# Weight set-up, group matrix, first loads and image ends moved in a four-stage kernel on one core

## The chip, the cores and the metric

The kernel runs on one core of a Trainium2 chip. A core has five engines that work side by side and wait for each other through semaphores: TensorE (PE, matrix products), VectorE (DVE), ScalarE (ACT), GpSimd (POOL) and SyncE (SP, which here only issues DMAs). Sixteen DMA engines move data; SP's transfers are one queue (q1) and ScalarE's another (q10). The metric is device microseconds of one execution, as the median of several.

## The reference

The input x is 4 images of 128 x 128 pixels with 128 channels, f32. Four layers follow, each on the group-normalised x (32 groups of 4 channels, over the whole image) and each added to x:

```python
x = x + L0(_gn(x))   # two 7x7 depthwise convolutions, sigmoid gates, softplus, 8 scan steps, @ W_out + b_out
x = x + L1(_gn(x))   # triangle product
x = x + L2(_gn(x))   # LSTM of 128 steps over the image rows
x = x + L3(_gn(x))   # row by row: new = row + relu(conv1d(previous row, 9 taps))
...
def _L1_conv_ref(x, Wa1, ba1, Wa2, ba2, Wb1, bb1, Wb2, bb2, ln2_g, ln2_b, Wg, bg, Wz, bz):
    a = sigmoid((x @ Wa1 + ba1) * (x @ Wa2 + ba2))
    b = sigmoid((x @ Wb1 + bb1) * (x @ Wb2 + bb2))
    g = sigmoid(x @ Wg + bg)
    z = einsum('bikc,bkjc->bijc', a, b)
    return g * (_ln(z, ln2_g, ln2_b) @ Wz + bz)
```

z has 16 channels; its layer norm runs over these. Each group norm needs a mean and a variance per image and group, so no layer can begin before the one ahead of it has finished an image's statistics, and the kernel lets each stage begin when the stage ahead is done altogether.

## The kernel before

Five stages stand one behind the other, with a barrier of all engines between them, as each ends in a block of its own: depthwise (0 to about 492 us) and mix (496 to 785) make layer 0, triangle (785 to 1270) layer 1, LSTM (1270 to 2077) layer 2, rowconv (2077 to the end) layer 3. Within a block each engine has one program, in order; what it waits for is written by hand as semaphore counts. Precise products are made of f16 pairs: a value's high half (`xh`, `gh`, ...) and its low half (`xl`, `gl`, ...), three products for one.

**Depthwise** goes over 32 quads of 4 channels. For quad q, GpSimd's `norm(q)` (L609) scales the loaded input dw_xq into dw_xe, with four instructions, one per image. SP's `turned(q)` (L568) then copies the upper half of dw_xe to the lower partitions of dw_xo. TensorE multiplies both with the taps dw_vt (L633). dw_xe, dw_xo and dw_vt have two buffers each. `norm(q)` waits until TensorE has finished quad q - 2, and so does the load of the taps of quad q (L557). SP's program for each q is: `turned(q + 1)`, the input load for q + 11 (L553), sometimes a store of coefficients, and the taps for q + 2.

**Mix** goes over 64 tiles, each of 1 MB loaded by SP (mix_hin, mix_xin) and 0.5 MB stored from ScalarE's queue (mix_xo). ScalarE splits off the high half (L304), VectorE the low one (L367), TensorE multiplies, ScalarE adds the bias and VectorE takes statistics (L374). Into this are woven the weights of the triangle, held in the object `tri`: SP loads one of 29 small pieces behind each of the tiles 8 to 36, GpSimd makes constants at the start of the stage, and VectorE makes the weights in eight parts, behind tiles 39 to 46 (`tri_weights`, L423 to L449).

**Each norm.** `group_norm_coefficients` opens triangle, LSTM and rowconv with a block of its own. GpSimd makes a 128 x 128 group matrix there (`group_matrix`, L59 to L67), TensorE multiplies the moments with it (L109), VectorE and ScalarE make scale and shift. Functions passed in put other first work into the same block, such as `first_loads` on SP. In LSTM these are the first x tile, four recurrent weights, four biases (0.5 KB each) and three loads of 1 MB: the first residual tile, the second x tile and the second residual tile.

**Triangle** goes image by image, 32 tiles of 4 rows each, four tiles in one pass of a loop. ScalarE's `hi(b, i, k)` makes high half and f32 copy of two tiles (L1225, L1228), GpSimd's `low` the low half (L1055). TensorE makes the gate product of a tile and its projections, which ScalarE and VectorE turn into a and b for the whole image. Then `triangle(b)` turns b, makes z (L1108), and the end of the image begins: VectorE's `normalise(b)` centres z in two halves (L1385, L1386), ScalarE squares (L1285), VectorE sums and makes the variance, ScalarE the root (L1289), VectorE the reciprocal and one Newton step (L1397 to L1401) and four multiplies (L1405), one for each quarter. TensorE transposes the quarters (L1195), ScalarE makes the high halves (L1294) and VectorE the low ones (L1413). Only then come the outer products with Wz: `outer(b, i, tt)` gives one tile of the output. They are worked off in the loop over the next image: VectorE multiplies with the gate into tri_xo (L1328, a leave), GpSimd adds the residual tri_xr (L1064), SP stores. GpSimd's program there is, for tt = 0 to 3: a `low` for the tile two ahead, then the `add` of tile tt. After the last image a loop of its own works off the outer products (L1311 on ScalarE, L1097 on GpSimd, L1458 on VectorE).

## Time and profile before

| | |
|---|---|
| median of 3 runs | 2696.62 us (2696.32 to 2697.82) |
| the profiled execution | 2701.29 us |
| its span in the profile | 2699.6 us |
| granted TensorE clock, mean | 0.96 |
| busy share of the span | TensorE 88%, VectorE 70%, ScalarE 61%, GpSimd 38% |

The profile is one execution; times in it are microseconds from the start of the span. A row of the timeline has the start, the duration, the engine, the line of the kernel, the operation, what it writes and reads, a count if several alike stand together, and in brackets how long the engine was idle before it and what ended that. SPq and ACTq rows are the issuing of a DMA, not its transfer. In the table of windows the numbers are the busy us of TensorE's products, its weight loads (PEld), VectorE, ScalarE and GpSimd, each with the number of instructions, then the granted clock (PEclk, 1.00 is full speed), the mean busy share of the 16 DMA engines and what they moved.

### The profile page before, as it was taken

The numbers are of one execution on the slowest core, as the hardware profiler recorded it, in microseconds if no ns is written. First come the engines' busy times: TensorE is split into PE (matmuls) and PEld (weight loads), VectorE is DVE, ScalarE is ACT, GpSimd is POOL, SyncE is SP. The second block draws the span as 40 slices with busy tenths as digits, with TensorE's granted clock in tenths as the row PEclk, the third lists the DMA queues.
The fourth block names the chain that finished last, engine by engine and source line by source line (L and its number), as shares of the span: only waits on it lengthen the run. The fifth ranks groups of instructions, "written<-read, shape, count | busy, mean of one in ns | idle before, by whom it ended". The sixth has DMA issues, their size and how long they took to land. (4 is left out here: it accounts for less than half of the span.)

```text
span 2699.6 us, 49480 instructions
## 1 busy us (share of the span) xinstructions
PE 2382.5 (88%) x16234; PEld 1651.2 (61%) x16234; DVE 1880.1 (70%) x3582; ACT 1645.1 (61%) x3083; POOL 1024.0 (38%) x1056
## 2 busy tenths in 40 slices
PE   4999999677767767763999999999996999999999
PEld 1333333233235555542888888888885888888887
DVE  6667656566666667678577667766776777777777
ACT  2676666555567867763777777777875333333333
POOL 1222221000024857658433433334332444444444
PEclk9999999799988989988999999999998999999999
DMA  8888855799973857658333333333333232323231
GB/s 288 243 247 233 245 149 158 247 368 371 352 247 101 281 178 264 217 180 275 131 110 124 140 140 124 111 138 140 138 109 114 100 118 101 117 101 117 103 118 55
DMA packets 282795, 478.75 MB, mean 177 GB/s; under 512 B 15826, under 2 KB 149474, under 8 KB 268386
## 3 DMA queue, kind: packets, MB, share of 16 engines
q1 hardware_dynamic: 148770, 410.49, 43.5%
q10 hardware_dynamic: 133952, 67.38, 9.0%
q8 instruction: 35, 0.57, 0.1%
q14 instruction: 38, 0.31, 0.0%
HBM read 291.16 MB, written 167.77 MB: 170 GB/s over the span
## 5 line engine op out<-in xcount | busy, mean ns | idle before, releaser
L1600 PE MATMUL lstm_z<-lstm_hs,lstm_wr 128*128 128x256 f32 x2048 | 486.6, 381 | 4.2 <-DVE lstm_hs L1723 3.2
L1600 PEld LDWEIGHTS lstm_z<-lstm_hs,lstm_wr 128*128 128x128 f32 x2048 | 370.6, 191 | 47.9 <-DVE lstm_hs L1723 3.9
L1762 POOL TENSOR_TENSOR lstm_xl<-lstm_xn,lstm_xh 128x512 f16<-128x512 f32 x128 | 177.3, 1386 | 449.5 <-ACT lstm_xh L1654 449.5
L1644 ACT ACTIVATE lstm_z<-lstm_z,lstm_bias 128x256 f32<-128x256 f32 x768 | 320.1, 442 | 24.7 <-PE lstm_z L1600 8.0
L1690 DVE TENSOR_TENSOR lstm_prod<-lstm_z,lstm_cell_gate 128x512 f32<-128x512 f32 x256 | 177.1, 692 | 210.6 <-ACT lstm_cell_gate L1644 210.6
L1594 PE MATMUL lstm_z<-lstm_xh,lstm_wh 128*128 128x256 f16 x1024 | 280.1, 274 | 9.8 <-DVE lstm_wl L162 9.8
L1594 PE MATMUL lstm_z<-lstm_xl,lstm_wh 128*128 128x256 f16 x1024 | 280.0, 273 | 0.0
L1594 PE MATMUL lstm_z<-lstm_xh,lstm_wl 128*128 128x256 f16 x1024 | 279.9, 273 | 0.0
L633 PE MATMUL dw_gate<-dw_xe,dw_vt 128*64 128x512 f32 x512 | 242.5, 596 | 25.7 <-DMA dw_xo<-dw_xe 22.0
L633 PE MATMUL dw_gate<-dw_xo,dw_vt 128*64 128x512 f32 x512 | 242.6, 596 | 0.0
L609 POOL TENSOR_SCALAR dw_xe<-dw_xq,dw_coef 128x576 f32<-128x576 f32 x128 | 109.5, 870 | 349.5 <-PE dw_val L633 334.2
L633 PE MATMUL dw_val<-dw_xe,dw_vt 128*64 128x512 f32 x512 | 241.6, 594 | 0.0
L633 PE MATMUL dw_val<-dw_xo,dw_vt 128*64 128x512 f32 x512 | 241.5, 594 | 0.0
L1938 ACT ACTIVATE rc_pair_hi<-rc_pair 128x256 f16<-128x256 f32 x128 | 53.3, 417 | 249.8 <-POOL rc_pair L2007 249.8
L1670 ACT ACTIVATE lstm_tanh_c<-lstm_cell_gate 128x256 f32<-128x256 f32 x256 | 106.7, 417 | 140.8 <-DVE lstm_cell_gate L1696 136.0
L1055 POOL TENSOR_TENSOR tri_xl<-tri_xn,tri_xh 128x512 f32 (+1 forms) x128 | 151.6, 1191 | 107.1 <-ACT tri_xn L1228 86.6
L633 PEld LDWEIGHTS dw_gate<-dw_xe,dw_vt 128*64 128x64 f32 x512 | 69.5, 137 | 170.7 <-issue 162.7
L784 DVE SCALAR_TENSOR_TENSOR dw_bt<-dw_val,dw_bt 128x512 f32<-128x512 f32 x128 | 86.2, 689 | 123.3 <-PE dw_val L633 106.7
L2004 POOL TENSOR_TENSOR rc_even_lo<-rc_new,rc_even_hi 128x256 f16<-128x256 f32 x128 | 86.5, 676 | 205.1 <-ACT rc_even_hi L1936 205.1
L633 PEld LDWEIGHTS dw_val<-dw_xe,dw_vt 128*64 128x64 f32 x512 | 70.0, 137 | 147.8 <-issue 147.8
L1901 PE MATMUL rc_conv_even<-rc_even_hi,rc_wh 128*128 128x256 f16 x635 | 149.4, 277 | 7.7 <-ACT rc_even_hi L1936 7.1
L1902 PE MATMUL rc_conv_even<-rc_even_hi,rc_wl 128*128 128x256 f16 x635 | 148.1, 275 | 0.0
(287 smaller groups left out, 6592.2 us busy)
## 6 DMA issues: line engine op xcount, KB each, us to landing
dw_xq<-in_x_quads_dram SPq DMA_DIRECT2D x32, 1152.0 KB, 8.7
tri_xin<-x SPq DMA_DIRECT2D x72, 512.0 KB, 3.8
hf<-dw_bt ACTq DMA_DIRECT2D x64, 512.0 KB, 4.5
mix_hin<-hf SPq DMA_DIRECT2D x64, 512.0 KB, 5.9
mix_xin<-in_x_mix_dram SPq DMA_DIRECT2D x64, 512.0 KB, 7.0
lstm_xin<-x SPq DMA_DIRECT2D x32, 1024.0 KB, 8.6
lstm_xres<-x SPq DMA_DIRECT2D x32, 1024.0 KB, 7.0
x<-lstm_xout SPq DMA_DIRECT2D x32, 1024.0 KB, 5.0
```

What stands on the lines that cost most here:

```text
L609: nc.gpsimd.tensor_scalar(xe[:, q % 2, :, b, :, :].rearrange("p c r k -> p c (r k)"), xq[:, q % RING, b, :, :, :].rearrange("p c r k -> p ...
L633: last = nc.tensor.matmul(ps[u][half, :], vt[:, s, u, dc, kern, :], tile[:, s, u, :, :, dc:dc + SK].rearrange("p b r k -> p (b r) k"), sta ...
L1055: nc.gpsimd.tensor_tensor(plane_tile(xl, i, tt), halves_of(xn[:, tt, :]), plane_tile(xh, i, tt), ALU.subtract).then_inc(lo_done, 1)
L1594: nc.tensor.matmul(z[q][r % 2][:, g * N:(g + 1) * N], a[:, w, :], b, start=(g % 2 == 0 and p == 0), stop=False, skip_group_check=True)
L1600: return nc.tensor.matmul(z[q][r % 2][:, g * N:(g + 1) * N], wr[:, GATE_W[g], :], hs[:, q, :], start=False, stop=True, skip_group_check=True)
L1644: return nc.scalar.activation(out, z[q][s][:, g * N:(g + 1) * N], fn, bias=bc[:, GATE_W[g]:GATE_W[g] + 1], scale=DESCALE)
L1670: nc.scalar.activation(tc[:, q, :], cg[:, q, 0, :], ACT.Tanh).then_inc(tc_ready[q], 1)
L1690: nc.vector.tensor_tensor(prod[:, q, :, :].rearrange("c a n -> c (a n)"), z[q][s][:, 0:2 * N], cg[:, q, :, :].rearrange("c a n -> c (a n)" ...
L1762: nc.gpsimd.tensor_tensor(xl[:, k, b, :], xn[:, b, :], xh[:, k, b, :], ALU.subtract).then_inc(xl_done, 1)
L1901: nc.tensor.matmul(ps, wh[:, w, :], hi[:, :, i:i + cols], start=(i == 0), stop=False)
L1902: nc.tensor.matmul(ps, wl[:, w, :], hi[:, :, i:i + cols], start=False, stop=False)
L2004: nc.gpsimd.tensor_tensor(inner(el), new[:, s, :, :, 0], inner(eh), ALU.subtract).then_inc(even_lo, 1)
```

## The change

The triangle's 29 loads and LSTM's four bias loads move into depthwise: SP issues two of these 33 behind the taps load of each quad from the third on. The constants (behind `norm(4)`) and the weights (nine parts, behind `norm(19)` to `norm(27)`) are made there by GpSimd, and mix has none of it. One group matrix is made by GpSimd at the very start, kept, and handed to the three norms. LSTM's three 1 MB loads are issued in the block behind that of the norm. In the triangle `hi(b + 1, 0, 1)` is called at the end of image b behind `hi(b + 1, 0, 0)`, ahead of the squares; the gate products of the next image's first two tiles stand behind the z products; `normalise` makes variance, root, reciprocal and Newton step for each half of the rows; and `outer(b, 0, tt)` waits for the low half of quarter tt alone.

```diff
-                group_matrix(nc, pool, group_ready, g)
...
-                pe.wait_ge(group_ready, 3)
...
-                    if 0 <= t - 2 * DEPTH < len(tri_loads):
-                        dst, src = tri_loads[t - 2 * DEPTH]
-                        sp.dma_start(dst, src).then_inc(tri_in, 16)
-                    if t == NP - 4:
-                        sp.wait_ge(tri_step, 3)
-                        sp.dma_start(tri.pbias[0:1, :, :], bh[:, :, :]).then_inc(tri_moved, 16)
-                        sp.dma_start(tri.pbias[1:2, :, :], bl[:, :, :]).then_inc(tri_moved, 16)
-                sp.wait_ge(tri_moved, 32)
...
-                    if 0 <= t - (2 * DEPTH + len(tri_loads) + 2) < 8:
-                        tri_weights(t - (2 * DEPTH + len(tri_loads) + 2))
-                    elif t % (TILES // 2) == 4 and t > TILES // 2:
+                    if t % (TILES // 2) == 4 and t > TILES // 2:
...
+        for k in range(4):
+            tri_loads.append((lstm_bias[:, k:k + 1], biases[k].rearrange("a h -> h a")))
...
                     if q + 2 < QUADS:
                         sp.wait_ge(val_done, GROUP * (q + 1))
                         load_v(q + 2)
+                    for dst, src in tri_loads[2 * (q - 2):2 * (q - 1)] if q >= 2 else ():
+                        sp.dma_start(dst, src).then_inc(tri_in, 16)
+                    if q == QUADS - 3:
+                        sp.wait_ge(tri_step, 3)
+                        sp.dma_start(tri.pbias[0:1, :, :], bh[:, :, :]).then_inc(tri_moved, 16)
+                        sp.dma_start(tri.pbias[1:2, :, :], bl[:, :, :]).then_inc(tri_moved, 16)
+                sp.wait_ge(tri_moved, 32)
...
+                def tri_weights(part):
+
+                    if part == 0:
+                        pool.wait_ge(tri_in, 16 * len(tri_loads))
+                        nc.gpsimd.tensor_scalar(b32[:, :, :], b32[:, :, :], SW, None, ALU.mult)
+                        nc.gpsimd.tensor_scalar(g32[:, :], g32[:, :], SW, None, ALU.mult)
+                        nc.gpsimd.tensor_scalar(p32[:, :, :], p32[:, :, :], SW, None, ALU.mult)
+                        nc.gpsimd.tensor_scalar(wz_rep[:, :], wz_rep[:, :], SW, None, ALU.mult).then_inc(tri_step, 1)
+                    elif part == 1:
+                        pool.wait_ge(tri_step, 1)
+                        nc.gpsimd.memset(tri.pbias[:, :, :], 0.0)
+                        nc.gpsimd.tensor_copy(bh[:, :, :], b32[:, :, :])
+                        nc.gpsimd.tensor_copy(tri.gh[:, :], g32[:, :])
+                        nc.gpsimd.tensor_copy(tri.ph[:, :, :], p32[:, :, :]).then_inc(tri_step, 1)
+                    elif part == 2:
+                        pool.wait_ge(tri_step, 2)
+                        nc.gpsimd.tensor_tensor(tri.gl[:, :], g32[:, :], tri.gh[:, :], ALU.subtract)
+                        nc.gpsimd.tensor_tensor(tri.pl[:, :, :], p32[:, :, :], tri.ph[:, :, :], ALU.subtract)
+                        nc.gpsimd.tensor_tensor(bl[:, :, :], b32[:, :, :], bh[:, :, :], ALU.subtract).then_inc(tri_step, 1)
+                    elif part < 7:
+                        pool.wait_ge(tri_made, 3)
+                        for j in (2 * (part - 3), 2 * (part - 3) + 1):
+                            last = nc.gpsimd.tensor_scalar(blk[:, j, :], wz_rep[:, :], lng[:, 0:1], mask[:, j:j + 1],
+                                                           ALU.mult, ALU.mult)
+                        if part == 6:
+                            last.then_inc(tri_step, 1)
+                    elif part == 7:
+                        pool.wait_ge(tri_step, 4)
+                        nc.gpsimd.tensor_copy(tri.zh[:, :, :], blk[:, :, :]).then_inc(tri_step, 1)
+                    else:
+                        pool.wait_ge(tri_step, 5)
+                        nc.gpsimd.tensor_tensor(tri.zl[:, :, :], blk[:, :, :], tri.zh[:, :, :], ALU.subtract)
+
+                group_matrix(nc, pool, group_ready, group)
                 for q in range(QUADS):
                     norm(q)
+                    if q == 4:
+                        tri_constants()
+                    if 19 <= q < 28:
+                        tri_weights(q - 19)
...
-                    if start and tt == 0:
-                        pe.wait_ge(znl_done, b * 4 + 4)
-                    if not start:
+                    if start:
+                        pe.wait_ge(znl_done, b * 4 + tt + 1)
+                    else:
...
+                def gate_product(b, i, tt, opening):
+
+                    T = b * TILES + (i * (2 * PT) + tt)
+                    pe.wait_ge(lo_done, T + 1)
+                    if not opening:
+                        pe.wait_ge(g_done, T - 1)
+                    xht, xlt = plane_tile(xh, i, tt), plane_tile(xl, i, tt)
+                    products(halves_of(gps[tt % 2][:, :]), ((gh[:, :], xht), (gh[:, :], xlt), (gl[:, :], xht))
+                             ).then_inc(g_summed, 1)
...
+                        if first or not start or tt >= 2:
+                            gate_product(b, i, tt, first and start and tt < 2)
...
+                    if not last:
+                        pe.wait_ge(bl_done, b * (CI // CQ) + CI // CQ)
+                        for tt in range(2):
+                            gate_product(b + 1, 0, tt, True)
...
-                    hi(b, 0, 1, start=first, own=first)
+                    if first:
+                        hi(b, 0, 1, start=True, own=True)
...
                     if not last:
                         hi(b + 1, 0, 0)
+                        hi(b + 1, 0, 1)
...
-                    act.wait_ge(var_ready, b + 1)
-                    nc.scalar.activation(zs[:, 2, :], zs[:, 1, :], ACT.Sqrt).then_inc(root_ready, 1)
+                    for u in range(2):
+                        rows = slice(u * (H // 2), (u + 1) * (H // 2))
+                        act.wait_ge(var_ready, b * 2 + (u + 1))
+                        nc.scalar.activation(zs[:, 2, rows], zs[:, 1, rows], ACT.Sqrt).then_inc(root_ready, 1)
...
-                    LINKS = 7
+                    LINKS = 12
...
                     for u, rows in enumerate(halves):
                         dve.wait_ge(sq_done, b * 2 + (u + 1))
-                        last = nc.vector.reduce_sum(
-                            zs[:, 2, rows], zq[:, u * (ZN // 2):(u + 1) * (ZN // 2)].rearrange("j (i c) -> j i c", c=CI), AX.X)
-                    link(last)
-                    nc.vector.tensor_scalar(zs[:, 1, :], zs[:, 2, :], 1.0 / CI, LN_EPS * (SA * SA) ** 2,
-                                            ALU.mult, ALU.add).then_inc(var_ready, 1)
-                    dve.wait_ge(root_ready, b + 1)
-                    link(nc.vector.reciprocal(zs[:, 3, :], zs[:, 2, :]))
-
-                    link(nc.vector.scalar_tensor_tensor(zs[:, 0, :], zs[:, 3, :], -0.5, zs[:, 3, :], ALU.mult, ALU.mult))
-                    link(nc.vector.tensor_tensor(zs[:, 0, :], zs[:, 0, :], zs[:, 1, :], ALU.mult))
-                    link(nc.vector.scalar_tensor_tensor(zs[:, 3, :], zs[:, 0, :], 1.5, zs[:, 3, :], ALU.add, ALU.mult))
+                        link(nc.vector.reduce_sum(
+                            zs[:, 2, rows], zq[:, u * (ZN // 2):(u + 1) * (ZN // 2)].rearrange("j (i c) -> j i c", c=CI), AX.X))
+                        nc.vector.tensor_scalar(zs[:, 1, rows], zs[:, 2, rows], 1.0 / CI, LN_EPS * (SA * SA) ** 2,
+                                                ALU.mult, ALU.add).then_inc(var_ready, 1)
+                    for u, rows in enumerate(halves):
+                        dve.wait_ge(root_ready, b * 2 + (u + 1))
+                        link(nc.vector.reciprocal(zs[:, 3, rows], zs[:, 2, rows]))
+
+                        link(nc.vector.scalar_tensor_tensor(zs[:, 0, rows], zs[:, 3, rows], -0.5, zs[:, 3, rows],
+                                                            ALU.mult, ALU.mult))
+                        link(nc.vector.tensor_tensor(zs[:, 0, rows], zs[:, 0, rows], zs[:, 1, rows], ALU.mult))
+                        link(nc.vector.scalar_tensor_tensor(zs[:, 3, rows], zs[:, 0, rows], 1.5, zs[:, 3, rows],
+                                                            ALU.add, ALU.mult))
+                        for q in (2 * u, 2 * u + 1):
+                            part = slice(q * (H // 4), (q + 1) * (H // 4))
+                            nc.vector.tensor_tensor(zc[:, part, :], zc[:, part, :],
+                                                    zs[:, 3, part].unsqueeze(2).broadcast_to([P, H // 4, CI]),
+                                                    ALU.mult).then_inc(zn_done, 1)
...
-                    for q in range(4):
-                        rows = slice(q * (H // 4), (q + 1) * (H // 4))
-                        nc.vector.tensor_tensor(zc[:, rows, :], zc[:, rows, :],
-                                                zs[:, 3, rows].unsqueeze(2).broadcast_to([P, H // 4, CI]),
-                                                ALU.mult).then_inc(zn_done, 1)
...
-                sp.dma_start(bc[:, g:g + 1], bias[g].rearrange("a h -> h a")).then_inc(w_in, 16)
-            sp.dma_start(xres[:, 0, :, :], x2[:, 0:SPAN]).then_inc(res_in[0], 16)
-            sp.dma_start(xin[:, 1, :, :], x2_t[:, :, TILE:2 * TILE]).then_inc(x_in[1], 16)
-            sp.dma_start(xres[:, 1, :, :], x2[:, SPAN:2 * SPAN]).then_inc(res_in[1], 16)
...
+                sp.dma_start(xres[:, 0, :, :], x2[:, 0:SPAN]).then_inc(res_in[0], 16)
+                sp.dma_start(xin[:, 1, :, :], x2_t[:, :, TILE:2 * TILE]).then_inc(x_in[1], 16)
+                sp.dma_start(xres[:, 1, :, :], x2[:, SPAN:2 * SPAN]).then_inc(res_in[1], 16)
...
-                dve.wait_ge(w_in, 16 * 3 * GATES)
+                dve.wait_ge(w_in, 16 * 2 * GATES)
```

## Rows read from the trace of the kernel before

**Rows 1.** The page's chain that ended last, share of the span by engine

```profile
PE 22%; DMA 0%; ACT 0%; POOL 0%; issue 0%; DVE 0%; POOLq 0%; DVEq 0%
```

**Rows 2.** Busy time in three stretches: us from the start, then length, busy us of PE PEld DVE ACT POOL

```profile
300.00:400.00 100.00, 99.05 (x464) 32.91 (x462) 64.97 (x103) 64.09 (x66) 24.33 (x28) 1.00 0.64 177
...
500.00:680.00 180.00, 141.86 (x423) 58.82 (x424) 114.76 (x216) 101.25 (x207) 0.00 (x0) 0.91 1.03 369
...
680.00:720.00 40.00, 27.32 (x82) 10.84 (x81) 26.96 (x62) 20.16 (x42) 0.00 (x0) 0.96 1.04 345
```

**Rows 3.** Timeline of depthwise, GpSimd and SP's queue: start us, us, idle in brackets

```profile
303.67 3.23 POOL L609 TENSOR_SCALAR dw_xe<-dw_xq,dw_coef 128x576 f32<-128x576 f32 x4 [10.50 <-PE dw_val L633]
...
303.52 0.33 SPq L557 DMA_DIRECT2D dw_vt<-in_taps_dram  x1
...
306.93 0.47 SPq L568 DMA_DIRECT2D dw_xo<-dw_xe  x1
...
317.26 0.33 SPq L557 DMA_DIRECT2D dw_vt<-in_taps_dram  x1
```

**Rows 4.** List of DMA issues: count, KB each, median us to landing

```profile
dw_xo<-dw_xe SPq DMA_DIRECT2D x32, 576.0 KB, 4.9
...
lstm_bias<-in_L_conv_bi_dram SPq DMA_DIRECT2D x1, 0.5 KB, 5.1
...
tri_pbias<-mix_tri_bl SPq DMA_DIRECT2D x1, 0.1 KB, 6.7
```

**Rows 5.** Timeline of mix, ScalarE: first instruction of a tile, 16 tiles apart

```profile
637.33 1.15 ACT L304 ACTIVATE mix_hh<-mix_hin 128x512 f16<-128x512 f32 x2 [5.92 <-issue]
...
707.28 1.15 ACT L304 ACTIVATE mix_hh<-mix_hin 128x512 f16<-128x512 f32 x2 [2.36 <-DVE mix_hin L360]
...
773.50 1.15 ACT L304 ACTIVATE mix_hh<-mix_hin 128x512 f16<-128x512 f32 x2 [1.68 <-DVE mix_hin L360]
```

**Rows 6.** DMA queues in mix, 528 to 670 us: packets, MB, share of 16 engines

```profile
q10 hardware_dynamic: 34616, 17.39, 40.9%
```

**Rows 7.** Timeline of triangle's start, TensorE's product with the group matrix

```profile
787.17 0.60 PE L109 MATMUL tri_gn_pm<-tri_gn_mom,tri_gn_group 128*128 128x8 f32 x2 [1.15 <-POOL tri_gn_group L67]
```

**Rows 8.** Timeline from image 0 to 1: ScalarE, VectorE, TensorE, GpSimd

```profile
863.39 1.06 ACT L1285 ACTIVATE tri_zq<-tri_zc 128x1024 f32<-128x1024 f32 x1 [4.64 <-DVE tri_zc L1386]
...
868.73 0.95 DVE L1397 RECIPROCAL tri_zs<-tri_zs 128x128 f32<-128x128 f32 x1 [0.38 <-ACT tri_zs L1289]
...
870.69 2.50 DVE L1405 TENSOR_TENSOR tri_zc<-tri_zc,tri_zs 128x512 f32<-128x512 f32 x4
...
878.02 0.75 DVE L1328 SCALAR_TENSOR_TENSOR tri_xo<-tri_z,tri_bz,tri_gate 128x512 f32<-128x512 f32 x1 [1.55 <-PE tri_z L1108]
...
880.47 0.75 DVE L1328 SCALAR_TENSOR_TENSOR tri_xo<-tri_z,tri_bz,tri_gate 128x512 f32<-128x512 f32 x1 [1.70 <-PE tri_z L1108]
...
871.44 3.67 PE L1195 MATMUL tri_z<-tri_ident,tri_zc 128*128 128x128 f32 x16 [10.60 <-DVE tri_zc L1405]
...
876.52 0.61 PE L1108 MATMUL tri_z<-tri_zq,tri_zh 128*128 128x256 f16 x2 [1.41 <-DVE tri_zq L1413]
...
888.31 1.15 POOL L1055 TENSOR_TENSOR tri_xl<-tri_xn,tri_xh 128x512 f32 x1
```

**Rows 9.** Timeline of LSTM's start: SP's queue, ScalarE

```profile
1269.79 0.68 SPq L1516 DMA_DIRECT2D lstm_xin<-x  x1
...
1275.82 0.62 SPq L1522 DMA_DIRECT2D lstm_xres<-x  x1
...
1276.87 2.93 ACT L1654 ACTIVATE lstm_xh<-lstm_xin,lstm_coef 128x512 f16<-128x512 f32 x4 [2.33 <-PEq L92]
```

**Rows 10.** Two lines by themselves, LSTM's first and second x tile: issue and landing

```profile
DMA to landing us min/median/max: 5.9/5.9/5.9
...
DMA to landing us min/median/max: 8.0/8.0/8.0
```

**Rows 11.** Timeline of rowconv's start, ScalarE's first work on x

```profile
2082.13 2.93 ACT L1925 ACTIVATE rc_rowx<-rc_xin,rc_coef 128x512 f32<-128x512 f32 x4 [0.84 <-DMA rc_xin<-x]
```

171 lines of the change are left out of this document (68 added, 103 removed).

## The prediction

> **What bounds the kernel now.** The page comes first: its chain of waits [rows 1] is TensorE and nothing else, but it begins with the rows of the last stage, so it says what ends the row convolution and nothing of the four stages before. These hang on each other by a barrier, so each is read for itself in the table of windows [rows 2]. In depthwise TensorE is busy 99.05 of 100 us at the full granted clock, 2.4 GHz: only work that makes TensorE wait counts there. In mix the DMA share is 1.03 over 180 us, at 369 GB/s, while TensorE is busy 142 of 180: transfers set the pace. Triangle has four images; between two of them stands a chain from the last z product to the first stored tile, in which every engine waits in turn, and LSTM and rowconv begin with a chain for the norm's coefficients. These were read as timelines [rows 3, 5, 7 to 9, 11]; the list of DMA issues and the view of single lines give the landings [rows 4, 10].
>
> **Depthwise: what comes in.** GpSimd normalises a quad in 3.23 us and then waits 10.50 for TensorE [rows 3]. The group matrix goes ahead of the first quad and the constants behind the fifth; each is some seven short operations, under 4 us, and hides in such a gap. The nine parts of the weights are one to four operations each; the nearest row is a subtraction of 512 columns, 1.15 us [rows 8], so the longest part, 1024 columns, is an estimated 2.4, also inside 10.50. Without that cover they would cost their length, some 12 us. One part is different: part 0, behind quad 19, waits for all 33 loads. SP issues the last of them behind the taps of quad 20, whose issue is at 303.52, so at about 304.3. A 0.5 KB load landed after 5.1 us and one of 0.1 KB in mix's full queues after 6.7 [rows 4]: 309.4 to 311. With four small operations, an estimated 0.9 us, GpSimd comes to quad 20 at 310.3 and not at 303.67. Queued behind it are the four normalisations, then SP's transfer dw_xo (issued at 306.93 now, landing 4.9 later: 311.8), for which TensorE waits. TensorE wants quad 20 when quad 19 ends, which the next taps' issue at 317.26 shows: slack 5.4 us. Late by 6.6, so **+1.1**. Lower end 0 (the load lands a little over a microsecond sooner), upper +3.2 (it takes 6.7 and the operations twice my length). The other small loads, two per quad from the third on, stand in SP's queue between the taps and dw_xo. SP has 3 us between these issues, and the largest of them, 64 KB, is a ninth of dw_xo's 576: 0 by that slack; if the slack is gone it is the slower rival below. The two pbias stores are issued in quad 29 and land long before the barrier: 0.
>
> **Mix: what goes out.** VectorE loses the eight parts, SP the 29 loads. In the stretch that holds the parts, 680 to 720, the transfers run at 345 GB/s against 369 before [rows 2]: 40 x (1 - 345/369) = 2.6 us lost. The loads are mostly one row or one element per partition, an estimated 1180 packets; ScalarE's queue shows 34616 packets in 40.9% of 16 engines over 142 us, 27 ns each [rows 6], so 1180 x 27 / 16 = 2.0 us of a full DMA. Both together are 4.6. Against that: the DMA share in 680 to 720 is 1.04, so the engines had work queued and did not simply stand still. I take **-3.5**. Upper end -6: the 16 tiles with the parts took 707.28 - 637.33 = 69.95 us, the next 16 took 773.50 - 707.28 = 66.22 [rows 5], 3.7 apart, and the packets with it. Lower end -0.5: only the issues.
>
> The mean rate in mix, 369 GB/s, is above the figure that the Trainium skill, "DMA: Bandwidth & Descriptors" (Specifications), has as a core's HBM limit, about 358 GB/s; by that limit alone mix has nothing to give back, as it would be bound by its bytes. The trace does not agree with it as a hard ceiling. What it would make of the sum is the first rival.
>
> **Group matrix once.** In triangle, the averaging product starts 1.15 us late, waiting for the matrix [rows 7]. The rest of the chain follows it, so up to 1.15 is gained; late next are the first two x tiles, loaded at the barrier. **-1.0** (-0.5 to -1.15). In LSTM a ScalarE table load ends at the same time as the matrix' consumer, so it gives nothing by itself. In rowconv ScalarE waits for the load of x, 0.84 us longer than for the coefficients [rows 11]: 0.
>
> **Image ends.** Before, from the reciprocal at 868.73 [rows 8]: 0.95, three steps to 870.69, four multiplies to 873.19, TensorE's transposes from 871.44 to 875.1, ScalarE's high halves paced by them, VectorE's low halves, all four of which the first outer product awaits (876.52, 1.41 of it waiting), then VectorE's first leave at 878.02 and second at 880.47. In halves: reciprocal and three steps on 64 columns are an estimated 1.3 us instead of 1.96. From 868.5 the first multiply ends at 870.4, the second at 871.05; the second half's chain 1.3, its multiplies to 873.6, which is 0.4 later than now, as there are five more dependent steps. The transposes, 0.9 a quarter, then end at 874.8, and the first outer product has its low half (873.6 + 0.75) by then: 874.8, 1.7 earlier. The last low half ends at about 876.3, so the first leave is at 876.4, 1.6 earlier. The gate products of the first two tiles now run in TensorE's 10.60 us of waiting before the transposes, so the second leave follows after one outer product, about 1.1 us: 877.5, 3.0 earlier.
>
> From there GpSimd sets the pace. Its program is in order: a low, then add, low, add. Of the two lows at the start only the first can go ahead into the gap, as the second stands behind the first add. Eight operations of 1.22 from 877.2 end at 887.0, against 888.31 + 1.15 = 889.46 now [rows 8]: 2.4 earlier. ScalarE's four activations for these tiles, some 2.8 us, go into its 4.64 us of waiting before the squares [rows 8]; had it no such gap, the squares and all behind them would be late by that. I take 2.4 for each of three transitions, **-7.2**: bounds 1.4 (the wait of the first outer product, nothing more) and 3.0 (the second leave), so -4.2 to -9.0. After the last image there is no gate product to move; there VectorE's low halves and three aggregates follow the same transposes, and I take half the first outer product's gain, **-0.9** (0 to -2).
>
> **LSTM's start.** SP's last issue before the barrier ends at 1276.44, and ScalarE starts at 1276.87, behind the barrier and nothing else [rows 9]. Four biases and three 1 MB loads go out of that queue. Late next is the x tile, issued at 1269.79 and landing 5.9 later [rows 10], 1275.7. **-1.2** (0, if the rest of the norm ends no sooner than SP does, to -1.7, if the tile lands half a microsecond sooner beside fewer transfers). The large loads are issued at the new start; the second x tile landed 8.0 us after its issue, so at about 1283.8 [rows 10], which is where GpSimd comes to it: no new wait, and were there one, GpSimd has the whole first block to catch up. VectorE's weights no longer wait for the biases, which is hidden behind GpSimd.
>
> **Sum**: 1.1 - 3.5 - 1.0 - 7.2 - 0.9 - 1.2 = -12.7. The profiled execution took 2701.29 us (span 2699.6), so 2688.6; the median of the runs, 2696.62, lies 4.7 below it and becomes **2683.9**, 0.47% faster. All bounds together: -19.9 and -2.0.
>
> **Rivals.** First: mix is bound by its bytes, and what the small loads and VectorE leave is not used. The full DMA share speaks for it, the slower 680 to 720 against it. Then -9.2: 2687.4. Second: the image ends are paced not by GpSimd's count but by the loop behind it (its adds wait for the next residual load, which is issued only after earlier adds), and each transition keeps 0.7, half of the low bound: -7.6, 2689.0. That every engine waits at a transition speaks against it. Third, on the other side: the small loads delay dw_xo in each quad. With the 6.7 us of the pbias store [rows 4] added to dw_xo, against a slack of 5.4, each of 17 quads loses 1.3: +22, in place of the +1.1: +8 in all, 2705. It decides from 5.4 us of delay, and turns the sum at 5.4 + 13.8/17 = 6.2 us. Against it: a single small load's whole landing is 5.1, it is issued 3 us before dw_xo, and overlaps.
>
> **Chances.** Forecast 0.62, first rival 0.15, second 0.13, third 0.05, the first two together (-4.1, no change that counts) 0.05. A measurement here tells a change from 0.2%, 5.4 us. The forecast and the first rival are faster nearly always, the second in three cases of four: faster 0.84, same 0.11, slower 0.05. The range, 2675 to 2692, holds the forecast with its bounds (a little below them, as mix's upper one is an estimate) and both small rivals, and leaves out the third and the first two together.
>
> **What would show it.** Depthwise: one wait of TensorE for dw_xo near 317, of a microsecond, and none in other quads. Mix: three equal spans of 16 tiles near 66 us. Triangle: the barrier some 1 us earlier, reciprocal to first leave 7.9 us instead of 9.3. LSTM: ScalarE's first split 5.9 us after the x load. Wrong would be: waits for dw_xo in many quads; mix as long as before; a first GpSimd add much earlier but the next image no shorter.

## The result: 0.41% faster, and the profile after

The changed kernel took 2685.15 us, median of 14 runs (2679.18 to 2691.83); beside it the kernel before took 2697.07, median of 14 (2685.68 to 2701.47). The ratio of the two is 0.9959 (0.9948 to 0.9971): by it 11.1 us less (the medians differ by 11.9), where 12.7 were forecast, and 2683.9 us.

The profiled execution of the changed kernel took 2682.55 us with a span of 2680.8. That is 18.8 less span than the execution shown of before, more than the medians differ, so one trace against one trace would credit the change with too much. Both kernels were therefore profiled again, and stages compared over all executions. Lengths are in us, depthwise up to mix's first ScalarE row, the others from ScalarE's first row behind one barrier to that behind the next:

| stage | before, 2 executions | after, 3 executions | means differ | forecast |
|---|---|---|---|---|
| depthwise | 496.31, 495.08 | 495.35, 493.90, 495.25 | -0.9 | +1.1 |
| mix | 289.13, 283.37 | 279.16, 282.89, 284.51 | -4.1 | -3.5 |
| triangle | 484.35, 482.25 | 476.93, 477.14, 476.51 | -6.4 | -9.1 |
| LSTM | 806.95, 806.85 | 806.32, 805.49, 805.54 | -1.1 | -1.2 |
| rowconv | 622.86, 623.25 | 623.04, 624.28, 624.09 | +0.7 | 0 |
| span | 2699.6, 2690.8 | 2680.8, 2683.7, 2685.9 | -11.7 | -12.7 |

The total came within 2 us of the forecast, but the largest of its terms was too large, and gains that were not forecast made up most of that. To this extent the closeness is luck.

**Depthwise after**, GpSimd's timeline (start us, us, idle in brackets with what ended it), at the late quad of [rows 3]:

```profile
306.78 0.37 POOL L583 TENSOR_SCALAR dw_tri_b<-dw_tri_b 1x64 f32<-1x64 f32 x1 [14.90 <-DMA tied_lstm_bias<-in_L_conv_bc_dram]
...
308.47 3.24 POOL L556 TENSOR_SCALAR dw_xe<-dw_xq,dw_coef 128x576 f32<-128x576 f32 x4
...
316.11 3.24 POOL L556 TENSOR_SCALAR dw_xe<-dw_xq,dw_coef 128x576 f32<-128x576 f32 x4 [1.55 <-PE dw_val L636]
...
330.79 1.79 POOL L556 TENSOR_SCALAR dw_xe<-dw_xq,dw_coef 128x576 f32<-128x576 f32 x2 [10.53 <-PE dw_val L636]
```

SP's queue, the last small load and the transfer behind quad 20:

```profile
302.59 0.87 SPq L538 DMA_DIRECT2D tied_lstm_bias<-in_L_conv_bc_dram  x1
311.74 0.47 SPq L508 DMA_DIRECT2D dw_xo<-dw_xe  x1
```

TensorE, its one wait there:

```profile
316.66 0.61 PE L636 MATMUL dw_gate<-dw_xe,dw_vt 128*64 128x512 f32 x1 [0.74 <-DVE dw_bt L787]
```

The wait of part 0 is there as forecast: issue at 302.59, the loads in and GpSimd on at 306.78, quad 20 at 308.47. TensorE loses 0.74. The trace names VectorE's multiply as the last releaser; the dw_xo transfer landed 4.7 after its issue, at 316.44, and the two lie within a quarter of a microsecond of each other, both late for the same quad.

**Mix after**, table of windows (columns of [rows 2], then clock, DMA share, GB/s):

```profile
500.00:680.00 180.00, 142.94 (x442) 58.44 (x443) 120.10 (x228) 106.28 (x217) 0.00 (x0) 0.96 1.06 386
680.00:720.00 40.00, 30.36 (x90) 11.90 (x90) 24.35 (x45) 22.09 (x45) 0.00 (x0) 0.94 1.05 370
```

Against 369 and 345 GB/s before. The three equal spans of 16 tiles are there in this execution (65.06, 66.05 and 66.11 us between ScalarE's first rows of the tiles 0, 16, 32 and 48), but not in the two others of the changed kernel, where they run from 65.83 to 69.96.

**The image end after**, timeline from image 0 to 1, the engines that answer to [rows 8]:

```profile
848.78 1.23 DVE L1402 TENSOR_REDUCE tri_zs<-tri_z 128x64 f32<-128x1024 f32 x1 [4.22 <-PE tri_z L1111]
...
851.29 1.06 ACT L1300 ACTIVATE tri_zq<-tri_zc 128x1024 f32<-128x1024 f32 x1 [1.82 <-DVE tri_zc L1403]
...
856.34 0.55 DVE L1414 RECIPROCAL tri_zs<-tri_zs 128x64 f32<-128x64 f32 x1
...
860.27 1.29 DVE L1423 TENSOR_TENSOR tri_zc<-tri_zc,tri_zs 128x512 f32<-128x512 f32 x2
...
864.31 0.75 DVE L1345 SCALAR_TENSOR_TENSOR tri_xo<-tri_z,tri_bz,tri_gate 128x512 f32<-128x512 f32 x1
865.59 0.75 DVE L1345 SCALAR_TENSOR_TENSOR tri_xo<-tri_z,tri_bz,tri_gate 128x512 f32<-128x512 f32 x1 [0.53 <-PE tri_z L1111]
...
858.46 1.97 PE L1207 MATMUL tri_z<-tri_ident,tri_zc 128*128 128x128 f32 x8 [8.42 <-DVE tri_zc L1423]
861.02 1.97 PE L1207 MATMUL tri_z<-tri_ident,tri_zc 128*128 128x128 f32 x8 [0.60 <-DVE tri_zc L1423]
...
848.33 1.16 POOL L1058 TENSOR_TENSOR tri_xl<-tri_xn,tri_xh 128x512 f32 x1 [0.38 <-ACT tri_xn L1241]
865.14 1.27 POOL L1067 TENSOR_TENSOR tri_xo<-tri_xo,tri_xr 128x512 f32<-128x512 f32 x1 [15.64 <-DVE tri_xo L1345]
...
873.54 1.16 POOL L1058 TENSOR_TENSOR tri_xl<-tri_xn,tri_xh 128x512 f32 x1
```

From the reciprocal to the first leave are 7.97 us where [rows 8] have 9.29. GpSimd is in order as argued: one low went ahead (848.33) and the next stands behind the first add (865.14). For comparing transitions with each other, the text below counts from the first centring sum (848.78 here): first leave 15.53 after it, second 16.81. In before this sum stands at 860.88:

```profile
860.88 1.22 DVE L1385 TENSOR_REDUCE tri_zs<-tri_z 128x64 f32<-128x1024 f32 x1 [4.22 <-PE tri_z L1108]
```

The low at 873.54 is the image's seventh, as is the one at 888.31 in [rows 8]: 24.76 us after the sum, not 27.43. That is 2.7 sooner, where the forecast's count had 2.4. But from there on GpSimd is not what sets the pace. Its waits in the 75 us that begin 20 us behind the sum (total, times, longest):

```profile
POOL tri_xo L1067 <- DMA tri_xr<-x: 4.2, 8, 0.8
POOL tri_xl L1058 <- ACT tri_xn L1241: 3.3, 5, 0.9
```

In before they are 5.1 and 3.3. So it stands idle for the residual loads and for ScalarE in both kernels.

**LSTM after**, SP's queue and ScalarE, as in [rows 9]:

```profile
1251.44 0.64 SPq L1534 DMA_DIRECT2D lstm_xin<-x  x1
...
1253.81 0.45 SPq L1536 DMA_DIRECT2D lstm_w<-in_L_conv_Wcm_dram  x1
...
1256.53 0.33 SPq L1587 DMA_DIRECT2D lstm_xres<-x  x1
...
1257.18 2.93 ACT L1671 ACTIVATE lstm_xh<-lstm_xin,lstm_coef 128x512 f16<-128x512 f32 x4 [1.04 <-DMA lstm_xin<-x]
```

ScalarE's first split comes 5.74 after the x load's issue, not 7.08, and waits for that load, as forecast.

### The profile page after: what moved, and what is told of

Its sections match the earlier page's. It is cut to its first block and busy times, and to the rows that moved or that the text cites. A ratio compares the mean times of both kernels' runs of the same rounds, so it can differ in the third digit from the quotient of the medians.

```text
span 2680.8 us, 49505 instructions
## 1 busy us (share of the span) xinstructions
PE 2378.3 (89%) x16234; PEld 1650.2 (62%) x16234; DVE 1879.3 (70%) x3585; ACT 1648.1 (61%) x3087; POOL 1035.1 (39%) x1071
## 5 line engine op out<-in xcount | busy, mean ns | idle before, releaser
L1661 ACT ACTIVATE lstm_z<-lstm_z,tied_lstm_bias 128x256 f32<-128x256 f32 x768 | 320.4, 442 | 25.0 <-PE lstm_z L1617 8.5
L1067 POOL TENSOR_TENSOR tri_xo<-tri_xo,tri_xr 128x512 f32<-128x512 f32 x96 | 122.5, 1277 | 66.7 <-DVE tri_xo L1345 51.2
```

The source lines that it names most:

```text
L1067: nc.gpsimd.tensor_tensor(slot_tile(xo, k, u), slot_tile(xo, k, u), slot_tile(xr, k, u), ALU.add).then_inc(x2_done, 1)
L1661: return nc.scalar.activation(out, z[q][s][:, g * N:(g + 1) * N], fn, bias=bc[:, GATE_W[g]:GATE_W[g] + 1], scale=DESCALE)
```

## The experiments

**The changed kernel and the kernel before, each profiled again.** No edit.

> The changed kernel, unchanged, for a second profile and a ratio beside the next two kernels. Forecast: ratio about 0.996. If the stages are alike from run to run: mix 279, triangle 476.9, LSTM 806.3, rowconv 623.0. The rival, that mix's length is mostly chance, expects mix at 280 to 290. The clock theory expects LSTM at 803 to 807: its start gave back 3.5 us in the first profile and a fall of the clock near its end took 2.9.

> The kernel before, unchanged, for a second profile. If the stages are alike from run to run, every stage is within 0.5 us of the first profile: depthwise to the barrier 496, mix 289, triangle 484.4, LSTM 807.0, rowconv 622.9. The rival that mix's -10.0 us between the two first profiles is mostly chance expects mix to differ here by several us from 289 with nothing changed. The theory that TensorE's granted clock comes back at a moment of its own expects the three image transitions (first centring sum to first leave 17.14, 17.14 and 16.28 in the first profile) to be dealt out differently, 16.3 or 17.1 each, and LSTM or rowconv to move by 1 to 3 us.

Measured: changed kernel 2683.96 us, ratio 0.9953 (0.9937 to 0.9969); kernel before 2692.45 in one execution. The rows are in the table above. Mix alone differs by 5.8 us between the two executions of before; no other stage differs by more than 2.1 between executions of the same kernel. (LSTM, whose code is the same in nearly all kernels below, has 805.0 to 809.4 over them.) What follows: a term in mix needs several executions, and a term of 1 us in another stage needs a row that shows it.

**The image ends undone**, all else as changed:

```diff
-   for u, rows in enumerate(halves):      # normalise in two halves
+   link(nc.vector.reciprocal(zs[:, 3, :], zs[:, 2, :]))   # in one piece
-   gate_product(b + 1, 0, tt, True)       # ahead of the transposes
-   hi(b + 1, 0, 1)
-   pe.wait_ge(znl_done, b * 4 + tt + 1)   # each outer product its quarter
+   pe.wait_ge(znl_done, b * 4 + 4)
```

> The changed kernel with the image ends of the triangle as before (normalise in one piece, gate products and second high halves after it, the outer products waiting for all four low halves). My theory: 2.4 to 2.7 us per transition at the same clock and 0.9 to 1.5 at the last image, so the triangle goes from 476.9 to about 484 less the 1.2 that its start keeps, 483; total about +6 to +9 against the changed kernel. Rival, that the steady loop behind the transition takes the gain back: under 3 us.

Measured: 2689.85 us, ratio 0.9979 (0.9968 to 0.9991), triangle 482.15. Against the changed kernel beside it that is 0.0026, 7 us, of which the stage shows 5.3. So the image ends are the largest part of the gain, and smaller than forecast.

Why they are smaller is seen in the kernel before itself, timeline of VectorE and TensorE at its third transition:

```profile
1101.30 0.75 DVE L1328 SCALAR_TENSOR_TENSOR tri_xo<-tri_z,tri_bz,tri_gate 128x512 f32<-128x512 f32 x1 [0.92 <-PE tri_z L1108]
1102.60 0.75 DVE L1328 SCALAR_TENSOR_TENSOR tri_xo<-tri_z,tri_bz,tri_gate 128x512 f32<-128x512 f32 x1 [0.55 <-PE tri_z L1108]
...
1095.58 3.44 PE L1195 MATMUL tri_z<-tri_ident,tri_zc 128*128 128x128 f32 x16 [10.60 <-DVE tri_zc L1405]
1100.43 0.39 PE L1108 MATMUL tri_z<-tri_zq,tri_zh 128*128 128x256 f16 x2 [1.41 <-DVE tri_zq L1413]
```

The two outer products take 0.39 us here and 0.61 in [rows 8], the waits ahead of them (1.41) and of the transposes (10.60) are the same. In the third transition the 2.4 GHz level came back within the transposes (3.44 us, not 3.67) and held for the outer products (granted clock 1.00 in 1100.43 to 1102.00), in the first it was not there for either (0.50 in both stretches): the leaves come 16.28 and 17.58 after the centring sum, not 17.14 and 19.59. Of the six transitions in the two executions of before, three are of the one kind and three of the other: three late, as in [rows 8], and three early, as here. The forecast priced all of them by [rows 8], a late one.

What the change gained on each kind is seen in two places. To the seventh low of GpSimd, where the forecast counted, the late transitions take 27.5 us from the sum, the early ones 26.6, and the nine transitions of the changed kernel 24.7: 2.8 and 1.9 sooner, in the mean 2.4, as forecast. From one centring sum to the next, with the whole image between, the late transitions take 111.9, the early ones 109.5, the changed kernel's 109.3: a late transition kept 2.6 of its gain, an early one 0.2. What takes the gain of the early ones back in the loop over the image is not shown.

**The weights in mix again**, all else as changed; only the four LSTM biases and the group matrix stay in depthwise:

```diff
 # stage_mix
+   dst, src = tri_loads[t - 2 * DEPTH]
+   sp.dma_start(dst, src).then_inc(tri_in, 16)
+   tri_weights(part)                      # VectorE
 # stage_depthwise
-   if 19 <= q < 28: tri_weights(q - 19)   # GpSimd
```

> The changed kernel with the triangle's weights loaded and made in mix by VectorE as before (the four LSTM biases and the group matrix stay in depthwise). My theory: mix is 3.5 us longer than in the changed kernel, depthwise 1.0 shorter (no late quad 20), so +2.5 in all. Rival one, mix is bound by its bytes: mix the same, the total -1. Rival two, the first profiles are typical: mix +10, total +9.

Measured: 2686.95 us, ratio 0.9965 (0.9952 to 0.9978), mix 287.81. By times alone the 3.2 us (0.0012) to the changed kernel are not outside the intervals. By stages: the three executions with the weights in mix have a mean of 286.8, the nine without (all others but the two thrice ones) 283.4, so -3.4 with a scatter as large (283.4 to 289.1 with them, 279.2 to 287.2 without). The size is as forecast, but its split is not seen. The 345 GB/s in 680 to 720 [rows 2] came back as 376 here and 381 in the second execution of before, and the 16 tiles that hold the parts (32 to 48) took 71.01 us in the execution that the forecast read, but 66.68 and 66.79 in the two others with the parts, against 67.1 in the mean of the nine without. Most of the difference lies in the first 32 tiles, where most of the loads are: 138.6 against 134.9, again with a scatter as large.

**The parts, or the loads, three times in mix.** Two kernels, from the one above; the copies go to buffers that nothing reads:

```diff
+   def thrice(op, out, *args):            # parts: VectorE
+       for d in range(2): op(more(out), *args)
+       return op(out, *args)
```
```diff
-   dst, src = tri_loads[t - 2 * DEPTH]    # loads: SP
+   for dst, src in [tri_loads[t - 2 * DEPTH]] + [more[t - 2 * DEPTH] for more in tri_more]:
```

> The kernel with the weights in mix, each of VectorE's operations on them done three times (two more times into tiles that nobody reads): 5.6 us of VectorE work in eight parts become about 17. If VectorE's parts cost mix 2.6 us, as the forecast had it, two more of each cost 5 and mix is 5 us longer than with the weights in mix. Rival, mix is bound by its bytes and the parts hide behind the transfers: under 1 us.

> The kernel with the weights in mix, each of the 29 small loads issued three times (two more times into tiles that nobody reads). If 1180 packets cost 2.0 us, as the forecast had it, 2360 more cost 4 and mix is 4 us longer than with the weights in mix. Rival: the packets are hidden, or the DMA engines take them between others: under 1 us.

Measured: parts 2694.00 us, ratio 0.9995 (0.9984 to 1.0005), mix 296.21; loads 2689.63, 0.9981 (0.9970 to 0.9991), mix 291.51. Against the ratio of the kernel with one set that is 0.0030 and 0.0016 more, 8.1 and 4.3 us for two more sets: 4 per set of parts, 2.2 per set of loads, where the forecast had 2.6 and 2.0. For the parts the intervals lie apart, and the tiles 32 to 48 took 74.51 us; for the loads the intervals overlap, so their price is likely and not shown. The windows of the first show how:

```profile
500.00:680.00 180.00, 142.29 (x424) 57.85 (x424) 114.81 (x224) 100.88 (x206) 0.00 (x0) 0.94 1.04 374
680.00:720.00 40.00, 27.64 (x70) 10.69 (x70) 31.52 (x74) 19.76 (x41) 0.00 (x0) 0.83 0.91 291
```

With the extra parts on VectorE, busy 31.5 of 40 us, the DMA share falls to 0.91 and the rate to 291 GB/s. So mix is not bound by its bytes alone, and the first rival's reason falls. That taking the one set out gave time back rests on the -3.4 above, and with its scatter it is likely and not shown. The marginal prices add up to 6.2, more than 3.4: a first set seems to be partly hidden, the parts above all.

**TensorE's idle filled**, to hold the clock through the chains:

```diff
+   for _ in range(30 if not last else 36):            # before the transposes
+       nc.tensor.matmul(pbanks[0], gh, zh[:, 0:4, :], start=True, stop=True)
+   for _ in range(12 + 20): nc.tensor.matmul(spare, group, group, ...)   # LSTM; 12 + 16 in rowconv
```

Here, and in one_piece, four_quarters and early_undone below, part 0 follows quad 20 rather than 19.

> The changed kernel with the weights made one quad later (parts behind quads 20 to 28) and with products of constants, whose results nobody reads, in TensorE's idle stretches: 30 f16 products of 512 columns behind the gate products of each transition (36 at the last image), 12 and 20 small f32 products at LSTM's start, 12 and 16 at rowconv's start. Theory: at these places TensorE works at the lower granted clock level because it stood idle, and that costs. The first leave stays near 15.5 us behind the first centring sum, the second comes at 15.9 instead of 16.8; triangle 476.9 to 472 to 475; LSTM's first step 18.3 us after its start instead of 20.2; rowconv 2 us shorter; depthwise 1.0 shorter as quad 20 is no longer late: -6 to -10 us in all against the changed kernel. Rival: the clock level follows something else, or the fillers run at the lower level (30 x 0.43 = 12.9 us in a gap of 8.4) and hold up the transposes: +4.5 per transition, +14 and more in all.

Measured: 2683.78 us, ratio 0.9955 (0.9940 to 0.9970), triangle 476.25. TensorE at the first transition:

```profile
853.67 6.64 PE L1208 MATMUL tri_p<-tri_zh,tri_gh 128*128 128x512 f16 x30
...
862.24 1.54 PE L1215 MATMUL tri_z<-tri_ident,tri_zc 128*128 128x128 f32 x8 [1.94 <-DVE tri_zc L1431]
...
864.81 1.97 PE L1215 MATMUL tri_z<-tri_ident,tri_zc 128*128 128x128 f32 x8 [1.02 <-DVE tri_zc L1431]
...
866.57 0.63 PE L1114 MATMUL tri_z<-tri_zq,tri_zh 128*128 128x256 f16 x2
```

The first eight transposes take 1.54 us instead of 1.97, but the next eight and the outer products are slow again (granted clock 1.00 over the fillers, 0.77 over the first eight, 0.50 over the next), and the leaves stand at 15.53 and 16.81 as without the fillers. LSTM is no shorter either (805.13; its first step took 3.61). Expecting 6 to 10 us was wrong: fillers that end 1.94 us ahead of the transposes do not carry the 2.4 GHz level to the outer products.

**Normalise in one piece, and LSTM's three large loads in front of its barrier again** (part 0 behind quad 19 as in the change):

```diff
-   for u, rows in enumerate(halves):
+   link(nc.vector.reciprocal(zs[:, 3, :], zs[:, 2, :]))
 # first_loads of LSTM, behind the weights
+   sp.dma_start(xres[:, 0, :, :], x2[:, 0:SPAN]).then_inc(res_in[0], 16)
+   ...
```

> The changed kernel with normalise in one piece (the early gate products and high halves, and the wait for one quarter, stay), and LSTM's three large loads back in front of its first block. By my steps the first leave comes at 16.4 us or a little later behind the first centring sum and not at 15.5, the second 1.3 later; half of a transition's gain is gone: triangle about 480. Rival: the early gate products and high halves give it all, triangle 477. LSTM: the barrier waits for SP again, ScalarE starts 7.1 us after the stage's start and not 5.7, the first step is 1.2 later at the same clock. Rival: the four biases alone made the queue long, and ScalarE starts near 5.8.

Measured in one execution: 2683.66 us, triangle 473.84, LSTM 805.01. The triangle was expected at about 480, and its first leave at 16.4; the leave came at 15.5 as with the halves, and the stage is shorter and not longer. The next experiment takes this up. ScalarE and SP's last issue before the barrier in LSTM:

```profile
1259.22 2.93 ACT L1667 ACTIVATE lstm_xh<-lstm_xin,lstm_coef 128x512 f16<-128x512 f32 x4 [1.18 <-DMA lstm_xin<-x]
...
1257.50 0.72 SPq L1535 DMA_DIRECT2D lstm_xres<-x  x1
```

And the last of the four bias loads in before, whose three large loads stand behind it:

```profile
1274.24 0.43 SPq L1519 DMA_DIRECT2D lstm_bias<-in_L_conv_bc_dram  x1
```

The x load was issued at 1253.34, so the split stands at 5.88, and waits for the load, with the large loads in front. So taking out the four biases was enough: SP's last issue ends 4.88 us after the x load's, ahead of the load. By before's rows the three large loads alone would have been enough as well: without them SP's last issue ends with the bias at 1274.67, also 4.88 after the x load's. An issue takes 0.42 to 0.49 us for 0.5 KB and 0.43 to 0.72 for 1 MB here, and it was their sum that held the barrier. The forecast named the right wait; of the seven loads that the change takes out of that queue, either group would have done.

**One piece, early gate products undone, four quarters.** Three kernels, measured beside the changed kernel:

```diff
 # one_piece
-   for u, rows in enumerate(halves):
+   link(nc.vector.reciprocal(zs[:, 3, :], zs[:, 2, :]))
 # four_quarters: as one_piece, and
-   pe.wait_ge(znl_done, b * 4 + tt + 1)
+   if tt == 0: pe.wait_ge(znl_done, b * 4 + 4)
 # early_undone: halves and quarters as changed, and
-   gate_product(b + 1, 0, tt, True)
-   hi(b + 1, 0, 1)
```

> The changed kernel beside the former, on the same chip: ratio about 0.9955, triangle 477, mix between 279 and 287 as before, TensorE's depthwise stretch 448 to 449 with the late quad 20.

> The changed kernel with normalise in one piece and the weights made one quad later, all else of the change kept. If the halves only moved TensorE's transposes apart, and the late quad 20 was a wait of its own, this is shorter than the changed kernel: triangle 474 to 475.5 instead of 477, TensorE's depthwise stretch (first to last product) 447 instead of 448 to 449, -2 to -4 us in all, ratio to the kernel before 0.994. Rival, that the 473.8 with the halves undone was the clock's chance: triangle 476 to 477, ratio no better than the changed kernel's.

> The kernel of the first run of these four, with the first outer product waiting for all four low halves as before. If the wait for one quarter is what brings the first leave from 16.3 to 17.1 down to 15.5, it goes back to 16.3 or 17.1 here (by the clock level), the first outer product from 14.0 to 15.6, and the triangle is 3 to 5 us longer. Rival: VectorE's low halves set the leave and not the product's start: 15.5 stays.

> The changed kernel without the early gate products and early high halves (both stand behind the transposes again), weights one quad later; normalise in halves and the wait for one quarter stay. By my steps the first leave stays at 15.5 us behind the first centring sum, the second is later by one gate product, at 17.4 to 18.1 instead of 16.8, and the low that could go ahead stands in line again: the next image's first sum of projections (25.6 now, 28.4 before) at 27, triangle 480 to 481. Rival: the first leave sets all, triangle 477.

| kernel | time, us | triangle, us | first and third leave after the centring sum |
|---|---|---|---|
| changed | 2687.30, 0.9960 (0.9946 to 0.9973) | 476.51 | 15.53; 18.76 to 19.02 |
| one_piece | 2683.56, 0.9950 (0.9937 to 0.9963) | 474.53 | 15.50 to 15.55; 17.36 to 17.64 |
| four_quarters | 2685.72, one execution | 479.40 | 16.27 to 17.15; 18.36 to 20.70 |
| early_undone | 2689.02, one execution | 480.99 | 15.53; 19.00 to 20.34 |

Timeline of TensorE and VectorE, one_piece:

```profile
862.90 3.67 PE L1207 MATMUL tri_z<-tri_ident,tri_zc 128*128 128x128 f32 x16 [9.30 <-DVE tri_zc L1420]
...
866.37 0.63 PE L1111 MATMUL tri_z<-tri_zq,tri_zh 128*128 128x256 f16 x2
...
867.42 0.38 PE L1111 MATMUL tri_z<-tri_zq,tri_zh 128*128 128x256 f16 x2
...
867.85 1.40 DVE L1343 SCALAR_TENSOR_TENSOR tri_xo<-tri_z,tri_bz,tri_gate 128x512 f32<-128x512 f32 x2
```

And four_quarters:

```profile
859.35 3.68 PE L1207 MATMUL tri_z<-tri_ident,tri_zc 128*128 128x128 f32 x16 [9.30 <-DVE tri_zc L1420]
...
864.44 0.39 PE L1111 MATMUL tri_z<-tri_zq,tri_zh 128*128 128x256 f16 x2 [1.42 <-DVE tri_zq L1428]
...
865.30 1.41 DVE L1343 SCALAR_TENSOR_TENSOR tri_xo<-tri_z,tri_bz,tri_gate 128x512 f32<-128x512 f32 x2 [0.92 <-PE tri_z L1111]
```

The wait for all four quarters costs the 1.42 us read before, and here the outer products behind it ran at the high level (0.39), as in half of before's transitions: the wait taken away comes back in part as a slower product (0.63). Still the quarter waits are worth 4.9 us of the stage (479.40 - 474.53; 1.6 of it after the last image), the early gate products and high halves 4.5 (480.99 - 476.51), each by one execution of either kernel.

The halves are worth less than nothing. Their transposes begin 9.68 after the centring sum instead of 10.55, but end at 14.2 in both (two pieces of 1.97 with 0.60 between them, or one of 3.67), and the first leave comes at 15.5 either way. Behind that the one piece has TensorE's products at the high level sooner (0.38 at 867.42, 15.07 after the sum). In the changed kernel they are still slow at 865.13; the next, at 866.20, 17.42 after it, are quick (granted clock 0.51 in 864.30 to 865.50 and 1.00 behind it):

```profile
865.13 0.42 PE L1111 MATMUL tri_z<-tri_zq,tri_zl 128*128 128x256 f16 x1
...
866.20 0.38 PE L1111 MATMUL tri_z<-tri_zq,tri_zh 128*128 128x256 f16 x2
```

So the second leave follows the first at once (1.40 for two), and the third comes at 17.4 to 17.6 and not at 18.1 to 19.0 (the three executions of the changed kernel). The stage is 2.0 us shorter here. The six executions with the triangle as changed have 475.5 to 478.4, the two with one piece 473.8 and 474.5, so the sign holds and the 2.0 is rough. GpSimd's seventh low stands at 24.6 us after the sum in one_piece and at 24.7 in the changed kernel, so its count does not make the difference; that the clock level does is argued from these rows, not shown. one_piece is the best version by stages; by times it is not separable from the changed kernel.

## Why the prediction was right in its sum, point by point

- **Depthwise, +1.1: right, by a chain with an omission.** TensorE from first to last product took a mean of 448.5 us in the five executions with part 0 behind quad 19 and 447.4 in the nine with it later or in mix: +1.1. The one wait itself is 0.57 to 0.89 in the five. Two sizes in the chain missed and partly cancel: counted from the issue of quad 20's taps, the last small load landed 1.3 sooner than forecast, and the four operations behind it took 1.69 (306.78 to 308.47), not 0.9. The chain also left out that VectorE's lower-half copies and its multiplies stand behind the late quad; the trace names them rather than the transfer. No other quad had such a wait: the third rival falls. The stage still became 0.9 shorter, for two reasons that were not forecast and are there with the weights in mix too. TensorE's first product came at 32.9 to 34.6 us in every changed kernel against 35.1 and 35.05: it waits for the first dw_xo transfer, which landed 15.8 us after its issue in both executions of before and 14.4 in the one shown of after. And from the last product to mix's first row are 12.1 in all twelve, against 12.75 in both of before. The cause of either is open.
- **Mix, -3.5: size right** (-3.4 over twelve executions, with a scatter as large), its split not. The thrice kernels show that more parts cost time, which refutes the first rival's reason, and make it likely for the loads; that the parts' first set cost the 2.6 read from one execution did not come back in the two others. The Trainium skill's limit of about 358 GB/s for a core ("DMA: Bandwidth & Descriptors", Specifications), which spoke for that rival, does not hold as a ceiling for this one core: 386 GB/s over 180 us.
- **Group matrix once, -1.0: right.** ScalarE's first split stood 5.31 and 5.32 us after the triangle's start and stands at 4.10 to 4.11 in the three executions of the changed kernel. From the start to the first centring sum were 75.44 and 74.64 us, and are 74.05 in the mean of the twelve others (73.5 to 74.8). TensorE's product waits for no matrix any more:

```profile
775.04 0.59 PE L106 MATMUL tri_gn_pm<-tri_gn_mom,tied_group 128*128 128x8 f32 x2
```

- **Image ends, -7.2: the mis-sized step.** The three periods between centring sums were 332.8 and 331.5 us and are 328.0, 327.6 and 328.1: -4.2, the lower end of the bounds. It failed at "from there GpSimd sets the pace", and where it took 2.4 "for each of three transitions" from one of them. The gain at GpSimd's seventh low was 2.4 in the mean, as counted, but only 1.4 of it was left at the next centring sum: GpSimd stands idle in the loop behind. The part that went was that of the early transitions, half of before's, which had their first leave at 16.27 to 16.53, not 17.14 to 17.16, their second about 2 us sooner than the one read, and kept 0.2. This is what the second rival said of the loop, and 1.4 lies between its 0.7 and the forecast's 2.4; that the residual loads are the reason, as it had it, is not shown, as GpSimd waits for them about as long in both kernels (5.1 and 4.2). And one of the edits behind the term, the normalise in halves, took some 2 us of it back. After the last image 76.1 became 74.7: -1.4, not -0.9; with the wait for all four quarters put back it is 76.4.
- **LSTM, -1.2: right in place and size** (ScalarE's first split at 7.08 and 6.98 before, 5.74 to 6.02 after), though the biases alone, or by before's rows the large loads alone, would have given it. The stage's length hides it in part. The first recurrent step took 3.78 us in before and 1.99 in after; the last wait of 3.2 us, near the end, was followed by a product of 1.99 in before and of 3.78 in after:

```profile
2020.15 3.78 PE L1617 MATMUL lstm_z<-lstm_hs,lstm_wr 128*128 128x256 f32 x8 [3.21 <-DVE lstm_hs L1740]
```

  The same wait in before, [3.22], stood ahead of the same eight products in 1.99:

```profile
2041.99 1.99 PE L1600 MATMUL lstm_z<-lstm_hs,lstm_wr 128*128 128x256 f32 x8 [3.22 <-DVE lstm_hs L1723]
```

  So 1.8 us won at the start went back at the end. In all five executions with a fast first step the late one was slow; of those of changed kernels with a slow first step, two had it slow as well, at 808.9 and 809.4 us of stage.
- **Rowconv, 0: right** (622.9 and 623.3 before, 621.7 to 624.3 in the others).

With the two gains at depthwise's ends (-1.4 and -0.6, not forecast) the terms measured are -1.4 - 0.6 + 1.1 - 3.4 - 6.4 - 1.1 = -11.8, and with rowconv's +0.7, which is within its scatter, -11.1; the times say -11.1. The triangle gave 2.7 less than forecast (-6.4 for -9.1), and the unforecast 2.0 made up most of it. That the sum came out so near is luck in this.

## What to carry to other kernels

Read a repeated transition at each of its repeats before multiplying one of them: here the two clock levels made two prices, with the second leave 2 us apart. A gain that is counted at the first rows of a loop has to be followed to the loop's end: 2.4 us there were 1.4 behind it. A DMA share over 1 does not mean that a stage is bound by its bytes: two more sets of work on an engine that empties its buffers cost 8.1 us. And before a barrier add up the issues in a queue: that of a tiny load (0.42 to 0.49 us) took little less than that of 1 MB (0.43 to 0.72), and taking out the four tiny ones, or by the rows the three large ones, was enough.

## What the runs showed of the hardware that was not expected

TensorE's granted level after a wait of the same length is not fixed: after 3.2 us of waiting the same eight products took 1.99 us in one execution and 3.78 in another. Behind 30 products of constants at granted clock 1.00 the level fell within the next eight transposes (0.77; 1.54 us) and was low for the eight after them (0.50; 1.97).

GpSimd's cast of one row of 64 elements to 16 bits took 1.28 us beside a copy of VectorE's, and 0.23 in one_piece, where part 0 stands one quad later and no such copy runs:

```profile
311.75 1.21 DVE L775 COPY dw_xo<-dw_xe 64x2016 f32<-64x2016 f32 x1 [5.32 <-POOL dw_xe L556]
311.76 1.28 POOL L590 CAST dw_tri_bh<-dw_tri_b 1x64 f16<-1x64 f32 x1
```
```profile
318.57 0.23 POOL L590 CAST dw_tri_bh<-dw_tri_b 1x64 f16<-1x64 f32 x1
```

It is 1.28 or 1.29 in all five executions with part 0 behind quad 19 and 0.23 in the four with it behind quad 20. That the copy holds the cast up is what the common start and end suggest; no run shows it by itself.
